# First group handled tile by tile, and the first head's shifted taps copied within SBUF

**Profile.** How to read it: one execution, slowest core, us unless ns; L and a number is a source line. 1 busy time by engine, 2 the same in 40 slices (tenths; PEclk the granted TensorE clock), 3 DMA queues, 4 the chain that set the end, 5 groups by cost and what they waited for, 6 DMA issues and landing times.

```text
span 614.1 us, 13734 instructions
## 1 busy us (share of the span) xinstructions
PE 590.7 (96%) x4421; PEld 553.5 (90%) x4421; DVE 485.2 (79%) x1279; ACT 290.9 (47%) x521; POOL 386.7 (63%) x501
## 2 busy tenths in 40 slices
PE   7978999999999999999999999899999999999993
PEld 6758999999999989989999898899999999999992
DVE  6999687679789789598699879989887888887730
ACT  3426334434434435345261344566655666656731
POOL 5989898778878788789771272177444333334342
PEclk9998999999999999999999999999999999999997
DMA  6666315226336235151340147788878888888543
GB/s 177 214 215 175 100 39 172 61 74 177 88 85 167 55 105 160 51 141 47 86 112 2 53 159 242 238 236 223 240 212 221 235 227 241 232 235 247 128 56 47
DMA packets 60364, 91.76 MB, mean 149 GB/s; under 512 B 4261, under 2 KB 36005, under 8 KB 60314
## 3 DMA queue, kind: packets, MB, share of 16 engines
q1 hardware_dynamic: 53040, 74.26, 40.0%
q0 software_dynamic: 7168, 16.78, 13.0%
q10 hardware_dynamic: 106, 0.08, 0.1%
HBM read 74.02 MB, written 17.08 MB: 148 GB/s over the span
## 4 chain that ended last, share of the span: by engine, by line
PE 79%; DVE 7%; issue 3%; POOL 3%; DMA 3%; ACT 2%; SPq 1%; DVEq 0%; POOLq 0%; ACTq 0%
PE gu L685 19%; PE gu L844 14%; PE yb L563 11%; PE mb L861 10%; PE gu L723 7%; PE yb L844 7%; PE mb L535 4%; PE yb L615 3%; PE yb L535 2%; POOL kv L1253 1%; DMA yo<-in_L_ffn_sw_down_dram 1%; DVE prod L1518 1%; DVE ew L1814 1%; PE yb L815 1%; DMA x_t<-in_x_dram 1%
## 5 line engine op out<-in xcount | busy, mean ns | idle before, releaser
L685 PE MATMUL gu<-xT,sw 128*128 128x256 f32 (+2 forms) x1104 | 136.5, 281 | 0.0
L685 PEld LDWEIGHTS gu<-xT,sw 128*128 128x128 f32 (+2 forms) x1104 | 131.9, 180 | 0.5 <-issue 0.2
L1253 POOL TENSOR_TENSOR kv<-kT 128x256 f32 (+3 forms) x232 | 106.4, 497 | 0.0
L1270 POOL TENSOR_TENSOR kvl<-kv,kvh 128x1440 fp32r<-128x1440 f32 (+1 forms) x27 | 85.1, 3150 | 25.7 <-ACT kvh L971 25.4
L1518 DVE TENSOR_TENSOR prod<-yb,qT 128x64 f32<-128x64 f32 (+10 forms) x272 | 74.3, 284 | 17.6 <-PE yb L615 12.0
L971 ACT ACTIVATE kvh<-kv 128x1440 fp32r<-128x1440 f32 (+1 forms) x27 | 36.4, 1347 | 78.4 <-POOL kv L1260 37.5
L1538 DVE TENSOR_REDUCE oT<-prod 128x256 f32<-128x2048 f32 x32 | 72.9, 2278 | 0.1
L563 PE MATMUL yb<-kvh,tlast 128*128 128x288 f32 x280 | 66.0, 297 | 0.0
L1520 DVE TENSOR_TENSOR prod<-yb,qT 128x96 f32<-128x96 f32 (+10 forms) x238 | 63.7, 268 | 0.0
L861 PE MATMUL mb<-ed,midh 128*128 128x512 f32 x180 | 57.4, 400 | 0.0
L1814 DVE TENSOR_TENSOR ew<-raw_w,ew 128x704 fp32r<-128x704 f32 x64 | 55.2, 882 | 0.3 <-ACT ew L1120 0.3
(11 more groups left out here) (218 smaller groups left out, 1323.8 us busy)
## 6 DMA issues: line engine op xcount, KB each, us to landing
raw_w<-in_L_ffn_w_gate_dram SPq DMA_DIRECT2D x16, 704.0 KB
raw_w<-in_L_ffn_w_up_dram SPq DMA_DIRECT2D x16, 704.0 KB
raw_d<-in_L_ffn_w_down_dram SPq DMA_DIRECT2D x16, 512.0 KB, 4.4
tlast<-toeplitz_taps SPq DMA_DIRECT2D x20, 384.0 KB, 3.5
tstep<-tap_steps SPq DMA_DIRECT2D x20, 256.0 KB, 4.1
c_t<-in_ctx_dram SPq DMA_DIRECT2D x16, 256.0 KB, 5.2
x_t<-in_x_dram SPq DMA_DIRECT2D x16, 256.0 KB, 5.2
normalised_tokens<-xn SPq DMA_DIRECT2D x16, 256.0 KB, 2.9
```

The costliest lines, as they stand in the source:

```text
L685: last = pe.matmul(bank[0:m, u * GT:(u + 1) * GT], sw[:, c, a, col:col + m], xT[:, c, b, :], start=(c == 0 and (a, b) == PASSES[0]), stop= ...
L1253: last = pool.tensor_tensor(to[:, :, POFF[d]:POFF[d] + w], src[:, :, 0:w], src[:, :, d * B:HD * B], ALU.mult)
L1270: pool.tensor_tensor(kvl[:, s, 0:nb, :], kv[:, s, 0:nb, :], kvh[:, s, 0:nb, :].bitcast(fp32), ALU.subtract)\
```

**Timings so far.**

| | before |
|---|---|
| measured time, median of 3 | 615.86 us (615.29 to 622.57) |
| the profiled execution's own time | 616.53 us |
| its span | 614.1 us |
| busy: PE / DVE / ACT / POOL | 96% / 79% / 47% / 63% |
| PE busy in the window 0 to 6 us | 2.85 of 6.00 us |
| PE busy in 6 to 12 us | 5.21 of 6.00 us |
| PE busy in 30 to 32, 38 to 40, 46 to 48 us | 0.83, 0.75, 0.49 of 2.00 us |
| PE busy in 50 to 55 and 55 to 60 us | 5.00 of 5.00 us each |
| PE busy in 60 to 80 us | 20.00 of 20.00 us |
| DVE busy in 14 to 36 us | 21.4 of 22.0 us (sum of eleven windows) |
| chain that ended last, by engine | PE 79%, DVE 7%, issue 3%, POOL 3%, DMA 3% |

**Reference program.**

```python
def xattn(k, v, q, ssm_kernel, D, head_dim):          # k = v = ctx, q = layernorm(x), head_dim 8, 32 heads
    kv = jnp.einsum('bhil,bhjl->bijhl', k_, v_)
    y = irfft(rfft(kv, n=1024) * rfft(ssm_kernel, n=1024))[..., :512]   # causal convolution over l
    out = y + kv * D[None, None, None, :, None]
    out = jnp.einsum('bijhl,bhil->bjhl', out, q_)
    ...
x = x + xattn(ctx, ctx, layernorm(x), ssm_kernel, D, 8)
h = layernorm(x)
# 16 experts, top 4, capacity 256, inner size 352, and a shared expert of inner size 704
x = x + experts(h) + (silu(h @ sw_gate) * (h @ sw_up)) @ sw_down
```

**Patch.** The first group is taken apart into its two tiles. SyncE issues in this order: taps, `ctx` tile 0, gate rows, then (once the padded taps are whole) a copy that reads head 0's taps from their one partition of `pad` 128 times, each time shifted by one element, straight into the 128 partitions of `toep[0]` (256 KB), then the store of `first_dram`, `ctx` tile 1, `x` tile 1, and after the store has landed the shifted load of head 1. ScalarE issues the skip weights and `x` tile 0. Statistics, power, normalisation, turning and copying of group 0 go tile by tile; tile 1 of `ctx` is turned in the middle of head 0's convolution and tile 1 of `x` behind head 1's. `FIRST_POOL` goes from 3 to 4. On VectorE the splitting of the taps (`padhl`) goes behind its part of `kv`, the statistics of `x` tile 1 go into the middle of head 0's `multiply`, and those of group 1 into the middle of head 1's. The products of the identity at the start go from 5 and 17 to 2 and 12.

```diff
--- before.py
+++ after.py
@@ -257,7 +257,9 @@
 
 
         taps_in, taps_out = sem("taps_in"), sem("taps_out")
-        skip_in, x_more = sem("skip_in"), sem("x_more")
+        skip_in = sem("skip_in")
+        ctx_first, x_first = [sem(f"ctx_first{t}") for t in range(TT)], [sem(f"x_first{t}") for t in range(TT)]
+        tile_stat, tile_pow, tile_rs = sem("tile_stat"), sem("tile_pow"), sem("tile_rs")
         pad_whole, first_out = sem("pad_whole"), sem("first_out")
         first_in = [sem(f"first_in{n}") for n in range(WHOLE)]
         gate_in = sem("gate_in")
@@ -339,7 +341,7 @@
             return isinstance(n, int) and n < PLAIN
 
         BY_HALVES = (0, 1, 2, GH, GH + 1)
-        FIRST_POOL = 3
+        FIRST_POOL = 4
 
         def gu_bank(g, i):
             if isinstance(g, int) and g == NG - 1 and i in (2, 3):
@@ -375,9 +377,8 @@
                         sp.dma_start(c_t[:, t, :], c_g[g, t]).then_inc(ctx_in, 16)
                 for t in range(TT):
                     if "x" in parts:
-                        landed = x_more if isinstance(g, int) and g == 1 else x_in
                         sp.dma_start(x_t[:, bass.ds(g % 3, 1), t, :].rearrange("p s l -> p (s l)"),
-                                     x_g[g, t]).then_inc(landed, 16)
+                                     x_g[g, t]).then_inc(x_in, 16)
 
             def load_toep(n, k):
 
@@ -433,13 +434,18 @@
                         wait(sp, c_tr, TT * (g + 2))
                         load_group(g + 2)
 
-            load_group(0, parts="c")
-            load_group(0, parts="x")
+            sp.dma_start(tap_rows[:], taps).then_inc(taps_in, 16)
+            sp.dma_start(c_t[:, 0, :], c_g[0, 0]).then_inc(ctx_first[0], 16)
             sp.dma_start(gate_rows[:], gate_w).then_inc(gate_in, 16)
+            sp.wait_ge(pad_whole, 1)
+            src = bass.AP(pad[0:1, 0:1].tensor, 0, [[TW, 1], [1, P], [1, L]])
+            sp.dma_start(toep[0][:, 0, :].bitcast(fp32), src).then_inc(first_in[0], 16)
+            sp.dma_start(first_dram, pad[0:WHOLE, :]).then_inc(first_out, 16)
+            sp.dma_start(c_t[:, 1, :], c_g[0, 1]).then_inc(ctx_first[1], 16)
+            sp.dma_start(x_t[:, 0, 1, :], x_g[0, 1]).then_inc(x_first[1], 16)
             sp.wait_ge(first_out, 16)
-            load_first(0)
+            load_first(1)
             load_group(1, parts="x")
-            load_first(1)
             sp.wait_ge(taps_hl, 1)
             sp.dma_start(toep_dram, padhl[:].bitcast(fp32)).then_inc(taps_out, 16)
             sp.wait_ge(c_tr, TT)
@@ -616,16 +622,19 @@
                                          start=(i == 0), stop=(i == len(steps) - 1))
                 last.then_inc(conv, 1)
 
-            def prep_ctx(g):
-                pe.wait_ge(ctx_in, 32 * g + 32)
+            def prep_ctx(g, tiles=range(TT)):
+                if isinstance(g, int) and g == 0:
+                    pe.wait_ge(ctx_first[tiles[0]], 16)
+                else:
+                    pe.wait_ge(ctx_in, 32 * g)
                 wait(pe, n_l, TT * (g - 1))
-                for t in range(TT):
+                for t in tiles:
                     wait(pe, q_ev, TT * (g - 1) + t + 1)
                     transposes(mb[:, t, :], lambda c: c_t[:, t, c * P:(c + 1) * P]).then_inc(c_tr, 1)
 
-            def prep_q(g):
+            def prep_q(g, tiles=range(TT)):
                 wait(pe, lg_ok, g - 1)
-                for t in range(TT):
+                for t in tiles:
                     pe.wait_ge(x_nrm, TT * g + t + 1)
                     pe.wait_ge(k_ev, TT * g + t + 1)
                     transposes(mb[:, t, :], lambda c: xq[:, t, (LB - 1 - c) * P:(LB - c) * P]).then_inc(q_tr, 1)
@@ -764,12 +773,13 @@
                     pe.matmul(gu[:, 1, 0:P], ident[:], ident[:], start=True, stop=True)
 
             pe.wait_ge(consts, N_IDENT)
-            idle_products(5)
-            prep_ctx(0)
-            idle_products(17)
-            convolve(0, 0, {1: lambda: prep_q(0)})
+            idle_products(2)
+            prep_ctx(0, [0])
+            idle_products(12)
+            convolve(0, 0, {1: lambda: prep_q(0, [0]), LB // 2: lambda: prep_ctx(0, [1])})
+            convolve(1, 1)
+            prep_q(0, [1])
             prep_ctx(1)
-            convolve(1, 1)
             pe.wait_ge(gate_in, 16)
             pe.wait_ge(k_ev, 2 * TT)
             for c in range(LB):
@@ -940,7 +950,10 @@
                 act.activation(dst, src, ACT.Identity, bias=nb[:, t:t + 1], scale=rs[:, t:t + 1]).then_inc(signal, 1)
 
             def norm_q(g, tiles=range(TT)):
-                act.wait_ge(x_rs, g + 1)
+                if isinstance(g, int) and g == 0 and tiles[0] == 0:
+                    act.wait_ge(tile_rs, 1)
+                else:
+                    act.wait_ge(x_rs, g + 1)
                 for t in tiles:
                     wait(act, q_tr, TT * (g - 1) + t + 1)
                     norm(xq[:, t, ::-1], x_t[:, bass.ds(g % 3, 1), t, :].rearrange("p s l -> p (s l)"), t,
@@ -954,8 +967,8 @@
                     norm(xn[:, t, :], x1[:, bass.ds(g % 2, 1), t, :].rearrange("p s l -> p (s l)"), t,
                          trs, tnb, t_nrm)
 
-            def evacuate(dst, g, arrived, signal, free, free_at):
-                for t in range(TT):
+            def evacuate(dst, g, arrived, signal, free, free_at, tiles=range(TT)):
+                for t in tiles:
                     act.wait_ge(arrived, TT * g + t + 1)
                     wait(act, free, free_at)
                     tile = dst[:, bass.ds(g % 2, 1), :, t * P:(t + 1) * P].rearrange("p s c w -> p (s c) w")
@@ -1074,15 +1087,14 @@
                     copy_z(GH * g + 4)
                 round_mid(g - 1, 5)
 
-            act.dma_start(tap_rows[:], taps).then_inc(taps_in, 16)
             act.dma_start(skip_t[:], skip.rearrange("(h a) -> h a", a=1)).then_inc(skip_in, 16)
+            act.dma_start(x_t[:, 0, 0, :], x_g[0, 0]).then_inc(x_first[0], 16)
             act.wait_ge(consts, N_HALF)
             act.activation(ready[:], half_neg[:, 0:1], ACT.Copy)
-            act.wait_ge(pad_whole, 1)
-            act.dma_start(first_dram, pad[0:WHOLE, :]).then_inc(first_out, 16)
-            evacuate(kT, 0, c_tr, k_ev, c_tr, 0)
-            norm_q(0)
-            evacuate(qT, 0, q_tr, q_ev, q_tr, 0)
+            for t in range(TT):
+                evacuate(kT, 0, c_tr, k_ev, c_tr, 0, [t])
+                norm_q(0, [t])
+                evacuate(qT, 0, q_tr, q_ev, q_tr, 0, [t])
             evacuate(kT, 1, c_tr, k_ev, kv_m, 0)
             split_shared(0)
             act.wait_ge(gate_t, 1)
@@ -1233,12 +1245,19 @@
             def inverse_x(g):
                 inverse(xrs, xnb, xve, xnm, x_pow, x_stat, g + 1, x_nrm, x_rs)
 
+            def inverse_tile(t, ready, steps, signal):
+                one = slice(t, t + 1)
+                pool.wait_ge(ready, 1)
+                pool.tensor_tensor(xrs[:, one], xve[:, one], half_neg[:, one], ALU.pow).then_inc(steps, 1)
+                pool.wait_ge(steps, 1)
+                pool.tensor_tensor(xnb[:, one], xnm[:, one], xrs[:, one], ALU.mult).then_inc(signal, 1)
+
             def inverse_t(g):
                 inverse(trs, tnb, tve, tnm, t_pow, t_stat, g + 1, t_nrm, t_rs)
 
             def pairs(n, g, hl):
                 s = hl % 2
-                pool.wait_ge(k_ev, TT * g + TT)
+                pool.wait_ge(k_ev, TT * g + (1 if isinstance(n, int) and hl < GH // TT else TT))
                 if isinstance(n, int) and GH <= n < GH + 2:
                     pool.wait_ge(conv, n - GH + 1)
                 elif isinstance(n, int) and n == GH + 2:
@@ -1340,13 +1359,14 @@
             pool.wait_ge(k_ev, 1)
             for d in range(FIRST_POOL, HD):
                 if d == HD - 2:
-                    inverse_x(0)
+                    inverse_tile(0, tile_stat, tile_pow, tile_rs)
                 w = (HD - d) * B
                 last = pool.tensor_tensor(kv[:, 0, 0:LB, POFF[d]:POFF[d] + w], kT[:, 0, :, 0:w],
                                           kT[:, 0, :, d * B:HD * B], ALU.mult)
             last.then_inc(kv0_m, 1)
             pairs(1, 0, 1)
             pairs(2, 0, 2)
+            inverse_tile(1, x_stat, x_pow, x_rs)
             pairs(3, 0, 3)
             pairs(GH, 1, 0)
             inverse_x(1)
@@ -1481,14 +1501,22 @@
                 return x1[:, bass.ds(g % 2, 1), t, :].rearrange("p s l -> p (s l)")
 
             def prep_stats(g, tiles=range(TT)):
-                if isinstance(g, int) and g == 1:
-                    dve.wait_ge(x_more, 32)
-                else:
-                    dve.wait_ge(x_in, 32 * g if not isinstance(g, int) or g else 32)
+                dve.wait_ge(x_in, 32 * g)
                 wait(dve, x_rs, g)
                 if 0 in tiles:
                     dve.tensor_copy(carrier_d[:, 0:1], carrier_d[:, 1:2])
                 stats(lambda t: x_tile(g, t), xstat, xmv, xve, xnm, x_stat, tiles)
+
+            def first_stats(t, signal):
+                one = slice(t, t + 1)
```

(23 more changed lines are left out.)

**Predicted.** TensorE was taken as busy without a break behind the first 50 us, so start delays reach the end: VectorE's start +1.4 us and tile 1's statistics 1.6 us, together +3.0; 615.9 + 3 = 619.0 us, range 612.0 to 622.5.

**Effect.** The edit cost 1.1% of the run time.

| | before | after |
|---|---|---|
| median | 615.81 us | 623.41 us |
| the profiled execution's span | 614.1 us | 621.1 us |

The ratio is 1.0106 (95% interval 1.0084 to 1.0128): the changed kernel is slower by about 1.1%, 7.6 us by the medians, and outside the predicted range of 612.0 to 622.5 us. The executions of the two kernels hardly meet: fourteen of the 18 of the kernel before took 615.0 to 616.6 us and four took 619.4 to 623.4 us, while the 18 of the changed kernel took 622.7 to 624.7 us.

The account below looks back on a forecast made before the run.

Parts of the forecast that it names:

- The copy's length: Copy of head 0's taps out of one partition: issued near 4.8 us, long end of 3.7 to 8.0 us, landing near 13 us.
- A copy of 4 us: Strongest opposite case: convolution starts near 9.3 us, VectorE near 11.5 us, 2 to 3 us stay gained, 613 us.
- GpSimd's kv: Before head 0's convolution: by tiles, kv of head 0 could be whole near 9 us, 3 us earlier.
- The wait for the store: Store of first_taps, 3.43 us, queued behind the copy, holds VectorE before head 0: start near 16.5 instead of 15.14 us, +1.4.
- Tile 1's statistics inside head 0: On VectorE: tile 1's statistics, 1.6 us, now stand inside its full stretch and add to its late start.
- GpSimd shifts as much: GpSimd, waiting for ctx tile 1 and doing one more power, shifts as much as VectorE, +3.0 us.
- It arrives at the end almost unchanged: What the start, the first 50 us, gains or loses reaches the kernel's end almost unchanged.
- busy without a break behind 50 us: TensorE has gaps in the first 50 us only and is busy without a break behind that.

**Why the prediction was wrong.**

The forecast was +3 us, and the measured change is +7.6 us, 623.41 us against a range that ended at 622.5 us. The direction held, and so did the copy as the cause; the size of that term did not, one term was missing, and two steps behind it were not as described.

**Main cause.** Head 0's shifted taps are copied within SBUF out of a single partition, 128 reads of 2 KB, and this took 11.57 us; the convolution of head 0 waits for it and starts 3.9 us later than before. With the taps loaded from HBM again and all the rest of the change kept, the kernel took 616.7 us, so the copy makes 6.7 of the 7.6 us. Fed by 32 partitions (head 0's taps are then wrong, the bytes and the reads are as many) the copy took 3.7 us and the kernel 615.5 us; fed by partitions 0 to 3 it took 12.64 us and the kernel 624.0 us in one execution.

**The copy's length was the mis-sized term.** It was taken as at most 8.0 us, the longest landing of a 256 KB load from HBM, and so to land at 13 us; it landed at 16.05 us. That load writes to 128 partitions and touches no single one with all its bytes; its time was no bound for a copy that reads one. "SBUF — State Buffer" in the Trainium skill, section "Door 1: The DMA port swizzle", gives 27.6 GB/s for a transfer confined to partitions 0 to 3, which share one port; an estimate from it, 262,144 bytes at that rate, is 9.5 us, 2 us short of the 11.57 us measured. The trace agrees with the rate: while the copy ran, the DMA row of the changed kernel, in slices of 0.625 us of the first 25 us, read

```profile
GB/s 0 0 29 76 108 324 305 151 3 43 26 26 26 29 23 29 29 23 29 26 26 29 23 40 193 365 213 102 187 141 134 243 383 290 120 125 338 269 230 212
```

23 to 29 GB/s in slice after slice between two bursts above 300, and 256 KB in 11.57 us is 22.7 GB/s with its fixed part. That one partition and four take about the same time, and 32 a third of it, fits a port shared by the four. The runs show no more than that the four share their limit.

**With a quick copy the gain was smaller than thought.** A copy of 4 us was to let the convolution start near 9.3 us and to bring 613 us. Fed by 32 partitions it landed in 3.7 us, and the convolution started at 10.20 us, because GpSimd's kv was not whole sooner; the kernel took 615.5 us. In the changed kernel kv was whole at 9.92 us, 2.3 us earlier than before and not 3.

**The low clock was missing from the sum.** TensorE ran out of its identity products and stood idle for 5.7 us; the granted clock fell to 0.50 and stayed so until 20 us. With 36 of these products in place of the last 12, and so a clock of 1.00, VectorE started 1.9 us earlier and the kernel took 622.3 us: about 1.1 us of the loss are the clock's, and they too follow from the late copy.

**The wait for the store was named wrongly.** It was said that VectorE would be held until 16.5 us by the store of the first taps, queued behind the copy. The store had landed by 16.3 us, but VectorE started at 20.40 us, when the first half of the convolution was done.

**The statistics were mis-placed.** Tile 1's statistics inside head 0 were priced at 1.6 us, but a tile's statistics stood there before as well: head 0 took VectorE 8.05 us before and 8.13 us after. What is new is both tiles of group 1 inside head 1, 2.1 us. Together with the start that came 5.26 us later they made VectorE 7.4 us late at the fifth head's sum (47.20 against 39.78 us). What the 2.1 us cost at the end is open. With 1.3 us of them left out, the turning of the tokens, where TensorE waits for all engines, stayed at 56.1 us, and the median was no lower (624.6 us); but three of those ten executions took 622.2 to 622.5 us, below all 18 of the changed kernel, which would be about 1 us. (From 14 to 36 us VectorE was busy for 21.2 us before the change, not 21.4 us.)

**"GpSimd shifts as much" held for the amount, and named two of its three parts.** GpSimd's split of a piece of the shared expert's weights, whose end lets SyncE load again, moved from 30.96 to 38.39 us, as much as VectorE. 5.22 us of it are for kT of tile 1, which is turned inside the delayed convolution, and 0.79 us for one more power. The third part, 1.42 us, had not been foreseen: a wait for kT of group 1, which is turned behind head 1's convolution now and no longer ahead of it. The last two are the cost of the order by tiles on GpSimd. Beside VectorE's 2.1 us, they are why the kernel with the taps by HBM gained nothing though its convolution started 0.5 us earlier (11.78 against 12.29 us), and why a copy of 3.7 us won 0.1% only.

**"It arrives at the end almost unchanged" held, but TensorE did not simply run on.** It was said to be busy without a break behind 50 us. SyncE's loads came 7.43 us late. TensorE's first gate product came only 6.0 us late (60.16 against 54.16 us), since the kernel before has a stretch of low clock at 48 to 52 us, which the changed one lacks. Then TensorE, which before waits only 0.5 us (near 94 us) between 60 and 125 us, has a new wait for GpSimd that ends at 92.57 us (the lines of the waits from 60 to 125 us show a total of 1.2 us, once):

```profile
PE gu L718 <- POOL midl L1297: 1.2, 1, 1.2
```

Behind it the distance is 101.04 - 93.98 = 7.06 us, the 7.0 us of the spans. GpSimd is about as late there as it became near 53 us, where its power for the tokens waits for VectorE's statistics (52.97 against 45.55 us, 7.4 us); that the one follows from the other is read from the waits and was not tried. In all eight traces either the low clock or the wait stands: where the clock stayed at 1.00 behind the turning of the tokens (the changed kernel and the copies fed by 32 and by 4 partitions), TensorE waits 1.1 to 1.2 us for GpSimd; in the other five (the kernel before, the taps by HBM, the 36 identity products and the two without group 1's statistics) the clock fell, and this wait is missing.

**What to carry to other kernels.**

Here the copy cost what its narrow end cost: before replacing a trip through HBM by a copy within SBUF, count the partitions that the source touches, because one row fanned out to 128 partitions took 11.57 us, and a store of 12.5 KB to HBM and a load of 256 KB back from it took 7.2 us. And when a start is pulled apart to let one engine begin earlier, follow every engine that now does a step twice or whose input is made later: 2.1 us won at the first convolution had shrunk to 0.4 us twenty microseconds later.

**What the runs showed of the hardware.**

The slow copy held up what stood behind it in its queue, and even its issue: the store of 12.5 KB, issued at 5.08 us, had landed only by 16.3 us (without the copy: issued at 4.49, landed by 6.1 us), and SyncE's issue of the next load of 256 KB took 6.84 us (0.58 us for the same load without the copy). The partitions 0 to 3 together delivered no more than one of them, 12.64 against 11.57 us for 256 KB. Behind a like wait of TensorE, near 54 us, the granted clock fell to 0.50 in the kernel with more identity products and held at 1.00 in the changed one; what decides it was not tried.
